# Sliding-window attention and a quantised FFN on eight cores: zero point moved out of the weight loads, and the attention pipeline one stage deeper

### Which function is being tuned?

```python
def _dequant(wq, scale):
    return (wq.astype(jnp.float32) - ZERO_POINT) * scale[:, None]   # ZERO_POINT = 128
def ffn(x):
    g = jnp.einsum('bsh,ih->bsi', x, _dequant(gate_w, gate_scale))   # gate_w (8192, 2048)
    u = jnp.einsum('bsh,ih->bsi', x, _dequant(up_w, up_scale))
    h = jax.nn.silu(g) * u
    return jnp.einsum('bsi,hi->bsh', h, _dequant(down_w, down_scale))  # down_w (2048, 8192)

x = _layernorm(x + attn(x, Wq, Wk, Wv, Wo), axis=-1)
x = _layernorm(x + ffn(x), axis=-1)
```

### What does the change do?

It has three parts.

- Gate/up: the slab of -128 is gone and the weights (0 to 255) are loaded by plain converting DMAs. Nothing takes its place, since the input of these matmuls is the output of a layer norm without gain or offset, whose channels sum to zero for each token, up to rounding.
- Down: the slab of -128 is gone too, and the two loads of a slab become one. At the start of the stage, 64 matmuls with a column of ones sum h over its channels into one row (psH), VectorE copies the row to SBUF as f32, and each accumulation of 32 matmuls is opened by one more matmul, f32 with one contraction row, of -128 and that row.
- Attention: the transposing matmuls take item n-2 instead of n-1, and what follows them n-3 instead of n-2. The buffers of probabilities, sums and D become three; the mask moves to another place in SBUF. The PSUM buffers stay as they were.

```diff
--- before.py
+++ after.py
...
@@ -67,14 +68,16 @@
         d01_sb = ctx.enter_context(nc.sbuf_tensor("d01_sb", [128, 128], BF16))
         onc_sb = ctx.enter_context(nc.sbuf_tensor("onc_sb", [128, 1], F32))
         onr_sb = ctx.enter_context(nc.sbuf_tensor("onr_sb", [1, 128], F32))
-        sums_sb = ctx.enter_context(nc.sbuf_tensor("sums_sb", [128, 4], F32))
-        Dm_sb = ctx.enter_context(nc.sbuf_tensor("Dm_sb", [128, 256], BF16))
+        sums_sb = ctx.enter_context(nc.sbuf_tensor("sums_sb", [128, 6], F32))
+        Dm_sb = ctx.enter_context(nc.sbuf_tensor("Dm_sb", [128, 384], BF16))
+        nr_sb = ctx.enter_context(nc.sbuf_tensor("nr_sb", [1, 128], F32))
+        oncb_sb = ctx.enter_context(nc.sbuf_tensor("oncb_sb", [128, 1], BF16))
 
         def abv(off, n):
             return ab[:, off:off + n]
 
         x_bf_o, q_bf_o, k_bf_o, vT_o, wvres_o, wbuf_o = 0, 24576, 40960, 47104, 53248, 61440
-        attn_o, probs_o, pT_o, mask_o = 0, 16384, 17664, 18944
+        attn_o, probs_o, pT_o, mask_o = 0, 16384, 18304, 53248
         h_o, y1_o, wgu_o, wd_o = 0, 32768, 49152, 57344
 
         sg = ctx.enter_context(nc.semaphore("sg"))
...
@@ -266,7 +271,7 @@
             c_pv = [None] * NIT
             c_ae = [None] * NIT
 
-            for n in range(NIT + 2):
+            for n in range(NIT + 3):
                 @block.tensor
                 def _(t, n=n):
                     if n < NIT:
...
@@ -279,20 +284,20 @@
                         t.matmul(sc[:, 0:512], abv(qs, 128), abv(ks, 512), start=True, stop=True)
                         c_mm[n] = inc(t.matmul(sc[:, 512:640], abv(qs, 128), abv(ks + 512, 128),
                                                start=True, stop=True), "tm")
-                    if 0 <= n - 1 < NIT:
-                        m = n - 1
+                    if 0 <= n - 2 < NIT:
+                        m = n - 2
                         t.wait_ge(vv, c_D[m])
                         if m >= 1:
                             t.wait_ge(vv, c_pTe[m - 1])
                         last = None
                         for b in range(5):
                             last = t.matmul(pTp[:, 128 * b:128 * b + 128],
-                                            abv(probs_o + 640 * (m % 2) + 128 * b, 128),
-                                            Dm_sb[:, 128 * (m % 2):128 * (m % 2) + 128],
+                                            abv(probs_o + 640 * (m % 3) + 128 * b, 128),
+                                            Dm_sb[:, 128 * (m % 3):128 * (m % 3) + 128],
                                             start=True, stop=True)
                         c_tD[m] = inc(last, "tm")
-                    if 0 <= n - 2 < NIT:
-                        m = n - 2
+                    if 0 <= n - 3 < NIT:
+                        m = n - 3
                         t.wait_ge(vv, c_pTe[m])
                         if m >= 2:
                             t.wait_ge(vv, c_ae[m - 2])
...
@@ -314,27 +319,24 @@
                         v.wait_ge(tm, c_mm[n])
                         c_msk[n] = inc(v.tensor_tensor(scs[n % 2][:, :], scs[n % 2][:, :],
                                                        abv(mask_o + 640 * qt, 640), ALU.add), "vv")
-                    if 0 <= n - 2 < NIT:
-                        m = n - 2
+                    if 0 <= n - 3 < NIT:
+                        m = n - 3
                         mh, mqt = items[m]
                         v.wait_ge(tm, c_pv[m])
                         c_ae[m] = inc(v.tensor_copy(abv(attn_o + 1024 * mh + 128 * mqt, 128),
                                                     pvs[m % 2][:, :]), "vv")
-                    if 0 <= n - 1 < NIT:
-                        m = n - 1
+                    if 0 <= n - 2 < NIT:
+                        m = n - 2
                         v.wait_ge(tm, c_tD[m])
                         c_pTe[m] = inc(v.tensor_copy(abv(pT_o + 640 * (m % 2), 640), pTp[:, :]), "vv")
-
-                if n < NIT:
-                    @block.vector
-                    def _(v, n=n):
+                    if n < NIT:
                         v.wait_ge(ss, c_exp[n])
-                        c_rec[n] = inc(v.reciprocal(sums_sb[:, 2 * (n % 2) + 1:2 * (n % 2) + 2],
-                                                    sums_sb[:, 2 * (n % 2):2 * (n % 2) + 1]), "vv")
+                        c_rec[n] = inc(v.reciprocal(sums_sb[:, 2 * (n % 3) + 1:2 * (n % 3) + 2],
+                                                    sums_sb[:, 2 * (n % 3):2 * (n % 3) + 1]), "vv")
                         v.wait_ge(vv, c_rec[n])
                         c_D[n] = inc(v.scalar_tensor_tensor(
-                            Dm_sb[:, 128 * (n % 2):128 * (n % 2) + 128], d01_sb[:, :],
-                            sums_sb[:, 2 * (n % 2) + 1:2 * (n % 2) + 2], d01_sb[:, :],
+                            Dm_sb[:, 128 * (n % 3):128 * (n % 3) + 128], d01_sb[:, :],
+                            sums_sb[:, 2 * (n % 3) + 1:2 * (n % 3) + 2], d01_sb[:, :],
                             ALU.mult, ALU.mult), "vv")
 
             @block.scalar
...
@@ -342,12 +344,12 @@
                 s.wait_ge(sq, p0_sq)
                 for n in range(NIT):
                     s.wait_ge(vv, c_msk[n])
-                    if n >= 2:
-                        s.wait_ge(tm, c_tD[n - 2])
+                    if n >= 3:
+                        s.wait_ge(tm, c_tD[n - 3])
                     got = inc(
-                        s.activation(abv(probs_o + 640 * (n % 2), 640), scs[n % 2][:, :], AF.Exp,
+                        s.activation(abv(probs_o + 640 * (n % 3), 640), scs[n % 2][:, :], AF.Exp,
                                      bias=0.0, scale=1.0 / 128.0,
-                                     accum_out=sums_sb[:, 2 * (n % 2):2 * (n % 2) + 1]), "ss")
+                                     accum_out=sums_sb[:, 2 * (n % 3):2 * (n % 3) + 1]), "ss")
                     assert got == c_exp[n]
 
             if debug and "attn" in dumps:
...
@@ -564,12 +566,8 @@
                         if i >= 2:
                             g.wait_ge(tm, c_u[i - 2])
                         pn = "we" if i % 2 == 0 else "wo"
-                        cload = inc(g.dma_start(abv(wgu_o + 4096 * (i % 2), 4096), negc[:, :]), pn, 16)
-                        g.wait_ge(sems[pn], cload)
-                        inc(g.dma_start(abv(wgu_o + 4096 * (i % 2), 2048),
-                                        wg_is[ii, :, :], accum_op=ALU.add), pn, 16)
-                        inc(g.dma_start(abv(wgu_o + 4096 * (i % 2) + 2048, 2048),
-                                        wu_is[ii, :, :], accum_op=ALU.add), pn, 16)
+                        inc(g.dma_start(abv(wgu_o + 4096 * (i % 2), 2048), wg_is[ii, :, :]), pn, 16)
+                        inc(g.dma_start(abv(wgu_o + 4096 * (i % 2) + 2048, 2048), wu_is[ii, :, :]), pn, 16)
                     ld = cnt["we" if i % 2 == 0 else "wo"]
 
                     @block.tensor
...
@@ -634,11 +632,30 @@
                 break
 
             with nc.psum_tensor(f"psD0_{half}", [128, 1024], F32) as psD0, \
-                 nc.psum_tensor(f"psD1_{half}", [128, 1024], F32) as psD1:
+                 nc.psum_tensor(f"psD1_{half}", [128, 1024], F32) as psD1, \
+                 nc.psum_tensor(f"psH_{half}", [1, 1024], F32) as psH:
                 psD = [psD0, psD1]
                 c_wms = [None] * OC
                 d_mm = [None] * OC
                 d_ev = [None] * OC
+
+                @block.tensor
+                def _(t, half=half):
+                    last = None
+                    for i in range(32):
+                        t.wait_ge(vv, c_h[i][1])
+                        for tt in range(2):
+                            last = t.matmul(psH[:1, 512 * tt:512 * tt + 512], oncb_sb[:, :1],
+                                            abv(h_o + 1024 * i + 512 * tt, 512),
+                                            start=(i == 0), stop=(i == 31))
+                    inc(last, "tm")
+                tm_hs = cnt["tm"]
+
+                @block.vector
+                def _(v):
+                    v.wait_ge(tm, tm_hs)
+                    inc(v.tensor_copy(st_sb[:1, 0:1024], psH[:1, :]), "vv")
+                vv_hs = cnt["vv"]
 
                 for o in range(OC):
                     @block.gpsimd
...
@@ -646,12 +663,7 @@
                         if o >= 2:
                             g.wait_ge(tm, d_mm[o - 2])
                         pn = "we" if o % 2 == 0 else "wo"
-                        cload = inc(g.dma_start(abv(wd_o + 4096 * (o % 2), 4096), negc[:, :]), pn, 16)
-                        g.wait_ge(sems[pn], cload)
-                        inc(g.dma_start(abv(wd_o + 4096 * (o % 2), 2048),
-                                        wd_os[half, o, :, 0:2048], accum_op=ALU.add), pn, 16)
-                        inc(g.dma_start(abv(wd_o + 4096 * (o % 2) + 2048, 2048),
-                                        wd_os[half, o, :, 2048:4096], accum_op=ALU.add), pn, 16)
```

(18 more changed lines are left out.)

### What did one profiled run look like?

One profiled execution on the slowest core, in us unless ns is written; L12 is line 12 of the kernel. 1 busy time (PEld: TensorE's weight loads), 2 busy tenths in 40 slices (PEclk: granted clock), 3 DMA queues, 4 the chain that ended last, 5 costly groups with the idle time before them and its releaser, 6 DMA issues.

```text
span 2837.8 us, 23678 instructions; the slowest of 8 cores (2809.8 to 2837.8 us)
## 1 busy us (share of the span) xinstructions
PE 2097.5 (74%) x9360; PEld 935.6 (33%) x9360; DVE 565.5 (20%) x996; ACT 280.9 (10%) x513; POOL 246.3 (9%) x345
## 2 busy tenths in 40 slices
PE   0799555555895288888886888688888886888852
PEld 0344333333330033333332333233333332333300
DVE  0111566766113300000000000000000000000033
ACT  0000122222004200000000000000000000000022
POOL 1000000000000011111111111111111111111000
PEclk9999655555997699999998999899999998899976
DMA  9243000000420266666665666566666664666402
GB/s 218 35 75 59 19 1 1 1 1 1 75 45 0 56 122 121 116 119 119 121 131 97 121 124 119 104 119 119 119 120 121 125 123 100 123 119 121 72 0 118
DMA packets 50205, 248.31 MB, mean 88 GB/s; under 512 B 5809, under 2 KB 7986, under 8 KB 37170
## 3 DMA queue, kind: packets, MB, share of 16 engines
q0 software_dynamic: 49232, 228.61, 44.0%
q1 hardware_dynamic: 866, 18.20, 1.8%
HBM read 366.32 MB, written 8.39 MB: 132 GB/s over the span
## 4 chain that ended last, share of the span: by engine, by line
PE 45%; DMA 29%; DVE 11%; issue 5%; ACT 5%; another core or an unknown queue 3%; POOL 1%; DVEq 0%; ACTq 0%; POOLq 0%; SPq 0%
DMA ab<-wu_is 12%; PE psG L584 11%; DMA ab<-negc 10%; PE psD L665 10%; PE psU L592 8%; DMA ab<-wd_os 6%; PE psQ L190 4%; PE psW L392 4%; DVE ab L326 3%; DVE sc L315 3%; ACT ab L348 3%; PE psS L426 2%; PE psS L450 2%; DVE S_sb L515 1%
## 5 line engine op out<-in xcount | busy, mean ns | idle before, releaser
L584 PE MATMUL psG<-ab 128*128 128x512 bf16 x2048 | 514.5, 415 | 206.4 <-DMA ab<-wu_is 206.4
L665 PE MATMUL psD<-ab 128*128 128x512 bf16 x2048 | 474.3, 396 | 108.1 <-DMA ab<-wd_os 108.1
L592 PE MATMUL psU<-ab 128*128 128x512 bf16 x2048 | 452.5, 379 | 0.0
L584 PEld LDWEIGHTS psG<-ab 128*128 128x128 bf16 x2048 | 212.8, 105 | 504.1 <-issue 305.8
L665 PEld LDWEIGHTS psD<-ab 128*128 128x128 bf16 x2048 | 206.2, 101 | 376.2 <-issue 155.4
L604 DVE SCALAR_TENSOR_TENSOR ab<-psU,scl_sb,sq_sb 128x512 bf16<-128x512 f32 x128 | 90.2, 747 | 1049.7 <-PE psU L592 1049.7
L592 PEld LDWEIGHTS psU<-ab 128*128 128x128 bf16 x2048 | 200.3, 98 | 241.8
L289 PE MATMUL pT<-Dm_sb,ab 128*128 128x128 bf16 x640 | 88.6, 304 | 184.2 <-DVE Dm_sb L335 184.2
L619 ACT ACTIVATE sq_sb<-psG,scl_sb 128x512 f32<-128x512 f32 x128 | 88.0, 687 | 985.1 <-PE psG L584 985.1
L675 DVE SCALAR_TENSOR_TENSOR S_sb<-psD,scl_sb,S_sb 128x1024 f32<-128x1024 f32 x32 | 41.1, 1284 | 541.1 <-PE psD L665 541.1
L289 PEld LDWEIGHTS pT<-Dm_sb,ab 128*128 128x128 bf16 x640 | 58.4, 132 | 254.8 <-issue 254.8
(11 more groups left out here) (64 smaller groups left out, 1014.8 us busy)
## 6 DMA issues: line engine op xcount, KB each, us to landing
ab<-negc POOLq DMA_DIRECT2D x96, 1024.0 KB, 6.5
ab<-wg_is POOLq DMA_DIRECT2D x64, 512.0 KB, 7.0
ab<-wu_is POOLq DMA_DIRECT2D x64, 512.0 KB, 10.3
ab<-wd_os POOLq DMA_DIRECT2D x64, 512.0 KB, 8.8
ab<-wq_os POOLq DMA_DIRECT2D x16, 512.0 KB, 5.1
ab<-wo_os POOLq DMA_DIRECT2D x16, 512.0 KB, 5.1
ab<-x_all POOLq DMA_DIRECT2D x1, 6144.0 KB, 66.3
ab<-wv_ks POOLq DMA_DIRECT2D x16, 128.0 KB, 67.8
```

The lines of the kernel that those rows point to most:

```text
L584: last = t.matmul(psG[i % 2][:, 512 * tt:512 * tt + 512], abv(wgu_o + 4096 * (i % 2) + 128 * k, 128), abv(y1_o + 1024 * k + 512 * tt, 512) ...
L592: last = t.matmul(psU[i % 2][:, 512 * tt:512 * tt + 512], abv(wgu_o + 4096 * (i % 2) + 2048 + 128 * k, 128), abv(y1_o + 1024 * k + 512 * t ...
L665: last = t.matmul(psD[o % 2][:, 512 * tt:512 * tt + 512], abv(wd_o + 4096 * (o % 2) + 128 * i, 128), abv(h_o + 1024 * i + 512 * tt, 512), ...
```

### What were the times without the change?

| what | value |
|---|---|
| time, median of three | 2837.14 us (2833.78 to 2845.93) |
| profiled execution, its own time | 2839.38 us |
| its span (slowest core) | 2837.8 us (cores 2809.8 to 2837.8) |
| TensorE matmuls busy | 2097.5 us (74%) |
| VectorE busy | 565.5 us (20%) |
| ScalarE busy | 280.9 us (10%) |
| share of the DMA engines' time, queue that GpSimd issues | 44.0% |
| chain that ended last: TensorE, DMA, VectorE | 45%, 29%, 11% |
| granted TensorE clock, 360 to 560 us (attention) | 0.50 |
| granted TensorE clock, 1000 to 1620 us (first half's gate/up) | 0.92 |
| L190, 512 matmuls of the Q projection, back to back | 112.8 us |

### What was predicted before the run?

TensorE and weight loads were taken to bound the FFN, VectorE most nearly attention. Gate/up minus 244 us, down minus 43 and attention minus 68 sum to 355 us; with a little more, 2475 us, 8 times in 10 between 2415 and 2560.

### Faster or slower?

Change in run time: -11.6%.

| | before | after |
|---|---|---|
| time, median | 2836.88 us (10 runs) | 2509.05 us (9 runs) |
| ratio | | 0.8839, 95% interval 0.8822 to 0.8856 |
| predicted | | 2475 us, 2415 to 2560 |
| span of the slowest core | 2837.8 us (core 7) | 2508.2 us (core 3) |
| TensorE matmuls busy | 2097.5 us (74%) | 2110.9 us (84%) |

The kernel is 11.6% faster; 328 us went. TensorE does slightly more work than before and waits far less. These are the page's groups (part 5) for the FFN in the kernel after, against the earlier trace rows; the last figure before the bar is the mean of one in ns, and behind it stands the idle time ahead of the group.

What follows compares the result with a forecast made beforehand.

Steps and rivals of the forecast that it cites:

- its 68 us: Attention: reciprocal and D leave the item's loop, 0.53 us less per item over 128 items, minus 68 us.
- a little more: Attention: an unspecified extra saving beyond the 355 us sum of the three parts, included in the 2475 us.
- each further us of a load costs about 90 us in all: FFN: milder risk that eight cores reading without the write's pause stretch loads past 13.8 us; about 90 us per further us.
- The feared fall of the clock: FFN: granted clock averaging 0.7 adds 620 us to 1440 us of matmuls, some 3095 us; chance of any slower result 0.03.
- the term that failed most: Down: 582 us falls to 452.5 us, plus 55.6 us of f32 openings and 31 us of sums: minus 43 us.
- the 107 us of a higher clock: Attention: a granted clock above this stretch's 0.50 would raise the 68 us saving, up to 107 us.

### Why was the prediction right, and which terms were off?

The prediction said 2475 us, a saving of 362 us; 2509.05 us was measured, a saving of 328 us. Its mechanism held in all three parts. Gate/up gave 15 us less than forecast and down 19 us less; attention gave 10 us more than its 68 us, of which the forecast had counted some 7 us in its total as "a little more". The total lies in the stated range (2415 to 2560 us), though two terms were too large and one too small.

**Main cause: the load of an FFN slab fell below the time of the other slab's matmuls.** Of the 328 us, gate/up with its first loads gave 229 us. A buffer is reloaded while TensorE works on the other one for 13.8 us. Before, a reload was a write of -128 (7.8 us to the weights' issue) and then accumulating loads (10.9 us), 18.7 us in a row. Since both buffers gain from one wait, TensorE waited once for each pair of slabs, 4.8 us on average beside the first loads. The prediction had expected 11.5 us for a reload without the write, from the flight of the accumulating loads (10.1 us); plain ones fly 7.1 us, and the reload took 7.6 us. Both are under 13.8 us, so this error cost nothing. The two parts were taken away one at a time:

| FFN loads | reload | gate matmuls busy | idle ahead of them | time |
|---|---|---|---|---|
| write, accumulating (before) | 18.7 us | 514.5 us | 206.4 us | 2836.88 us (old attention and down) |
| write, plain | 15.4 us | 465.8 us | 115.0 us | 2596.19 us |
| no write, accumulating | 10.8 us | 454.5 us | 48.0 us | 2511.88 us |
| no write, plain (the change) | 7.6 us | 455.4 us | 41.6 us | 2509.05 us |

(Of the third row's gate matmuls 42 of 2048 records are missing.) Only what exceeds 13.8 us counts, once for each pair of slabs. The prediction's remark that each further us of a load costs about 90 us in all counted every slab; by the waits of the kernel before (33 in gate/up, 16 in down) it is nearer 50 us. The first two rows bear this out: 3.3 us of reload less took 91 us from the waits of gate/up, 28 us for each us, where counting every slab gives over 60. Removing the write is enough by itself: with it gone, the slower accumulating transfer cost nothing that could be measured (2511.88 against 2509.05 us, with 12 us to either side). With the write in place the kind of transfer did matter, 140 us in the two columns of the table. So the gains of the two do not add; the second is free once the first has passed the limit.

**The clock rose when the waits went, as forecast.** Before, the gate and down matmuls took 62 and 22 us more than the up matmuls, because they began after a pause at the lower clock. Now they exceed them by 3 and 4 us. With the write kept and plain loads, the granted clock stayed at 1.00 over 320 us with waits of up to 2.2 us, and some of the longer waits of that kernel (2.7 to 5.4 us) were followed by slow matmuls; in the kernel before, with waits mostly of 3.9 to 6.5 us, it had averaged 0.92 between 1000 and 1500 us. There a wait was followed by 1.9 us of slowness on average (62 us over 33 waits). The one at 1223.32 us of the kernel before cost about 8 us in all: 5.49 us, and then 9.89 us for 32 gate matmuls that take 7.07 us at the full clock.

**The feared fall of the clock did not come.** The strongest way to a slower kernel was a granted clock of 0.7 under matmuls without pauses. All eight cores worked through both gate/up halves at 1.00, 2.4 GHz, with TensorE busy 99 to 100% of the stretch. These are the windows view's rows of cores 0, 4 and 7 of the kernel after (stretch, us, busy of PE, PEld, DVE, ACT, POOL, clock, DMA share, GB/s):

```profile
core 0: us, PE busy (x) PEld busy (x) DVE busy (x) ACT busy (x) POOL busy (x), PEclk, DMA share, GB/s
900.00:1340.00 440.00, 440.00 (x2034) 199.22 (x2033) 43.69 (x62) 45.27 (x65) 31.73 (x60) 1.00 0.39 72
...
core 4: us, PE busy (x) PEld busy (x) DVE busy (x) ACT busy (x) POOL busy (x), PEclk, DMA share, GB/s
900.00:1340.00 440.00, 437.72 (x1998) 199.22 (x2036) 43.76 (x63) 45.25 (x65) 31.72 (x60) 1.00 0.39 72
...
core 7: us, PE busy (x) PEld busy (x) DVE busy (x) ACT busy (x) POOL busy (x), PEclk, DMA share, GB/s
900.00:1340.00 440.00, 440.00 (x2038) 199.35 (x2037) 43.70 (x62) 45.25 (x65) 31.73 (x60) 1.00 0.40 73
```

The Trainium skill ("TensorE: Matmul & The Clock Gate", section "Seeing it yourself") budgets 1.95 GHz for sustained dense matmuls on all cores, on the default power profile; this trace, with 2.4 GHz granted on all eight cores, doesn't agree. Which power profile the chip had is not on record.

**Gate/up: right mechanism, 15 us too much.** The prediction took 1173 us for before (the busy times of gate and up and the waits), and for after 905 us, twice the busy time of the up matmuls, and 24 us for the first load of each half and its slow start. The miss lies in the 1173 us. A group of 32 matmuls is recorded as 7.07 us long, but the next group starts 6.91 us later, so wherever one follows another without a wait 0.16 us is counted twice: 15.6 us in the kernel before. The same stretch, by its ends, took 1158 us.

The 929 us for after came out, and by luck. Here the double count is 20.6 us, and the first loads were 20 us dearer than forecast: 44.5 us were left (41.6 us of waits and 3 us of slow matmuls), not 24. The first of these waits, 30.7 us, begins when the layer norm's last matmul ends, and for 21 us of it the norm's last multiplication and subtraction and the conversion to bf16 are still running; the load is only its last 10 us:

```profile
886.49 0.53 POOL L569 DMA_DIRECT2D ab<-wg_is  x1 [147.87 <-ACT ab L529]
...
896.28 8.43 PE L582 MATMUL psG<-ab 128*128 128x512 bf16 x32 [30.67 <-DMA ab<-wu_is]
```

A wait put down to a DMA had been read as if all of it were the DMA.

**Down: the term that failed most, 24 us and not 43.** The prediction priced the correction at 55.6 us for the openings and 31 us for the sums. Measured: 64 openings at 1.05 us are 67 us, and the sums take 19.2 us at the start of each half, 38 us. That is 19 us more, which is the whole miss: 11.6 us for the openings and 7.5 us for the sums. The opening's price had been taken from f32 matmuls of the layer norm, 0.87 us each, which have a weight of one column; this one has 128 columns in f32, and its weight load takes 182 ns against the norm's 84. That the 0.18 us of difference come from there is argued, not shown; another candidate is the weight load of the bf16 matmul behind the opening, which begins together with its matmul (both at 1377.87 us) where inside a row of matmuls it leads by 0.22 us. The kernel before holds this very shape, one contraction row and 128 columns in f32, in the layer norm, at a granted clock of 0.50:

```profile
940.04 2.04 PE L504 MATMUL psB<-st_sb,onr_sb 1*128 1x512 f32 x2 [11.94 <-DVE st_sb L497]
...
941.88 1.91 PE L505 MATMUL psB<-st_sb,onr_sb 1*128 1x512 f32 x2
```

One of them takes 1.84 us (940.04 to 941.88), so 0.92 us at the full clock by an estimate from this row: closer than 0.87, and still under the 1.05 us measured. The Trainium skill (same page, section "Weight-path perf modes — Fast Weight Load (FWL) and DoubleRow") says that the fast weight load is not used for FP32; the trace agrees in so far as a bf16 load of 128 columns took 98 ns. The price as a whole was measured: without the correction the kernel took 2422.16 us, 86 us less. So the down stage had about 110 us to gain and paid 86 us of it back. With down as before the kernel took 2541.89 us, 31 us more with 15 us to either side, which fits the traces' 24 us and would by itself also fit 43. What settles 24 us are the two traces, 582.4 and 558.0 us for the same stretch, and the measured price of the correction.

**Attention: right, 78 us and not 68.** The loop lost reciprocal and D, as forecast (0.53 us), and 0.10 us besides: the transposing matmuls start 0.15 us after the copy, where they had started 0.25 us after D. With this part alone the kernel took 2758.07 us, ratio 0.9705, and its item took the same 2.50 us. The clock stayed at 0.50 there, so the 107 us of a higher clock did not come.

### What carries over to other kernels?

With two buffers, write down the whole reload, from the release of the buffer to the landing of the last byte, beside the matmuls of one slab: steps in a row add up, and a step is worth removing only as long as the sum is over the limit. A zero point is cheapest where the input's own sum is zero, and next where it can be taken out of the weights as one row; count the row too, for here it took back 86 of about 110 us. Before you credit a wait to a DMA, look when that DMA was issued.

### What did the runs show of the hardware?

- A converting load that writes 512 KB (int32 to bf16, the second of two issued together) took 7.1 us from issue to landing plain and 10.3 us accumulating without the write of -128; with the write ahead of it, 7.8 and 10.3 us.
- GpSimd's issue of such a DMA took 0.54 us plain and 1.16 to 1.19 us accumulating.
- An f32 matmul of one contraction row, 128 columns of weight and 512 columns held TensorE for 1.05 us ahead of bf16 matmuls at the full clock, where a bf16 one of 128 rows takes 0.22 us.
- The granted clock stayed at 1.00 over a stretch with waits of up to 2.2 us; behind most waits of 3.9 to 6.5 us the next 32 matmuls took 8.4 to 10 us where they take 7.07 us at the full clock.
- Eight cores held the full clock (1.00) over 440 us of matmuls almost without pause (99 to 100% busy).
